# Matmuls with unread results in front of five TensorE steps of the last chain

## The edit

A helper issues a number of matmuls of a 128 x 128 bf16 identity by 512 columns of the up weights into PSUM bank 5. Nothing reads that bank afterwards. They are issued 7, 2, 7, 9 and 2 at a time, ahead of five steps of the last two tiles' sequence.

```diff
+            def keep_busy(count):
+
+                for _ in range(count):
+                    mm(ps[:, 5, :], identb[:, :], wupq[:, 0, :])
+
...
             context(last, T - 1, G - 1)
             ffn(T - 2, 8)
             merge_group(T - 1, 3)
+            keep_busy(7)
             ffn(T - 1, 5)
+            keep_busy(2)
             ffn(T - 1, 6)
             ffn(T - 2, 10)
             ffn(T - 1, 7)
             ffn(T - 1, 8)
             ffn(T - 2, 11)
             ffn(T - 2, 12)
+            keep_busy(7)
             ffn(T - 1, 10)
+            keep_busy(9)
             ffn(T - 1, 11)
+            keep_busy(2)
             ffn(T - 1, 12)
```

## The computation

```python
def act_quant(x, bits):
    qb = float(2 ** (bits - 1) - 1)
    scale = qb / jnp.clip(jnp.max(jnp.abs(x), axis=-1, keepdims=True), EPS, None)
    q = jnp.clip(jnp.round(x * scale), -qb, qb) / scale
    ...
def hbitlinear(x, w, bits):
    xq = act_quant(fwht(x), bits)      # Walsh-Hadamard transform, then 8-bit rounding per token
    wq = weight_quant(w)               # ternary weights
    return jnp.einsum('bsd,fd->bsf', xq, wq)
h = hbitlinear(hidden_states, w_up, ACT_BITS)     # 256 -> 512
h = jnp.square(jax.nn.relu(h))
return hbitlinear(h, w_down, ACT_BITS)            # 512 -> 256
...
x = _layernorm(x + _L0_ffn_ref(x, ...))
```

## Where the time went without the edit

| what | before |
| --- | --- |
| median of 3 runs | 512.59 us (511.55 to 515.33) |
| profiled execution, its own time | 515.37 us |
| its span | 513.6 us |
| mean granted TensorE clock | 0.922 |
| PE busy | 412.5 us (80%) |
| DVE busy | 391.2 us (76%) |
| ACT busy | 295.3 us (58%) |
| POOL busy | 216.1 us (42%) |

### One profiled run, no edit

How to read it: one execution, slowest core, us unless ns; L and a number is a source line. 1 busy time by engine, 2 the same in 40 slices (tenths; PEclk the granted TensorE clock), 3 DMA queues, 4 the chain that set the end, 5 groups by cost and what they waited for, 6 DMA issues and landing times.

```text
span 513.6 us, 11539 instructions
## 1 busy us (share of the span) xinstructions
PE 412.5 (80%) x4148; PEld 336.5 (66%) x4148; DVE 391.2 (76%) x744; ACT 295.3 (58%) x699; POOL 216.1 (42%) x157
## 2 busy tenths in 40 slices
PE   3988962765785838779989999999999999995742
PEld 1435631645574738658878888888888888884531
DVE  0876878996999987998485477878787887874564
ACT  2535997795999978996034353544535353543420
POOL 1400005994979794978323332422324132420100
PEclk9989995696989989999999999999999999998865
DMA  8960364114301241011300000000000000000000
GB/s 282 359 279 13 131 197 133 31 38 97 114 31 38 63 158 40 23 41 43 128 1 4 11 3 1 23 3 0 20 0 20 0 20 0 20 0 1 20 1 21
DMA packets 18659, 30.94 MB, mean 60 GB/s; under 512 B 2113, under 2 KB 11713, under 8 KB 17921
## 3 DMA queue, kind: packets, MB, share of 16 engines
q1 hardware_dynamic: 18624, 30.49, 18.0%
HBM read 24.16 MB, written 6.32 MB: 59 GB/s over the span
## 4 chain that ended last, share of the span: by engine, by line
PE 56%; DVE 15%; ACT 12%; issue 10%; DMA 5%; POOL 1%; SPq 1%; DVEq 0%; POOLq 0%; ACTq 0%
PE ps L437 46%; PE ps L559 5%; ACT hc L923 4%; PE ps L670 3%; ACT ps L915 3%; DVE reg_b L1343 2%; DMA ud_t<-ud_dram 2%; DVE ps L1336 2%; DVE reg_b L1277 1%; DMA xw<-x_fm 1%; DVE reg_b L1230 1%; ACT reg_b L895 1%; DMA reg_a<-rope_q 1%; POOL reg_b L1136 1%; PE ps L711 1%
## 5 line engine op out<-in xcount | busy, mean ns | idle before, releaser
L1136 POOL TENSOR_TENSOR reg_b<-reg_c,reg_a 128x1024 f32<-128x1024 f32 x56 | 130.4, 2369 | 61.4 <-DVE reg_c L1282 61.2
L1159 POOL TENSOR_TENSOR reg_b<-reg_b 128x768 f32<-128x768 f32 x32 | 57.9, 1810 | 118.3 <-DVE reg_b L1415 118.3
L437 PE MATMUL ps<-x1T,Mw 128*128 (+1 forms) x768 | 93.1, 278 | 1.0 <-DVE reg_b L1415 1.0
L437 PEld LDWEIGHTS ps<-x1T,Mw 128*128 128x128 f32 x768 | 88.3, 192 | 3.7 <-issue 1.7
L559 PE MATMUL ps<-ident,hc 128*128 128x128 f32 x456 | 70.7, 301 | 16.8 <-ACT hc L923 15.5
L923 ACT ACTIVATE hc<-reg_b,bc 128x512 f32<-128x512 f32 x96 | 69.0, 719 | 17.2 <-PE ps L559 13.9
L559 PEld LDWEIGHTS ps<-ident,hc 128*128 128x128 f32 x456 | 57.2, 155 | 27.6 <-ACT hc L923 24.7
L1343 DVE SCALAR_TENSOR_TENSOR reg_b<-reg_c,bc,ps 128x512 f32<-128x512 f32 x96 | 70.1, 735 | 0.0
L915 ACT ACTIVATE ps<-reg_b 128x512 f32<-128x512 f32 x112 | 65.7, 593 | 7.5 <-POOL reg_b L1136 7.5
L1336 DVE TENSOR_TENSOR ps<-ps,reg_b 128x512 f32<-128x512 f32 x80 | 54.7, 689 | 9.1 <-ACT ps L915 9.1
L1141 POOL TENSOR_TENSOR small<-small 128x1 f32<-128x1 f32 x24 | 13.3, 555 | 95.4 <-DVE small L1361 95.4
(11 more groups left out here) (150 smaller groups left out, 701.6 us busy)
## 6 DMA issues: line engine op xcount, KB each, us to landing
reg_a<-a_dram SPq DMA_DIRECT2D x4, 1024.0 KB, 7.6
Mw<-w_o SPq DMA_DIRECT2D x1, 2048.0 KB, 15.7
ud_dram<-reg_b SPq DMA_DIRECT2D x4, 512.0 KB, 4.3
zs_dram<-x1T SPq DMA_DIRECT2D x4, 512.0 KB, 3.7
ud_t<-ud_dram SPq DMA_DIRECT2D x8, 256.0 KB, 3.0
zs_t<-zs_dram SPq DMA_DIRECT2D x8, 256.0 KB, 2.7
xw<-x_fm SPq DMA_DIRECT2D x2, 512.0 KB, 7.1
mring<-w_q SPq DMA_DIRECT2D x4, 256.0 KB, 4.0
```

The lines of the kernel that those rows point to most:

```text
L437: return pe.matmul(o, l, r, start=start, stop=stop)
L1136: pool.tensor_tensor(dA[:, g % RING], delta_r[:, bass.ds(t, 1), :].to_broadcast([P, SA, DI]), Abc[:, g * SA:(g + 1) * SA, :], ALU.mult).th ...
L1159: pool.tensor_tensor(rq[:, g % 2].rearrange("p a c n -> p (a c n)"), pc[:, g % 2].rearrange("p a c n -> p (a c n)"), psn[:, g % 2].rearran ...
```

## Measured

| what | before | after |
| --- | --- | --- |
| median of 22 runs each, measured together | 513.65 us (511.55 to 516.95) | 511.46 us (509.14 to 516.06) |
| profiled execution, its own time | 515.37 us | 511.37 us |
| its span | 513.6 us | 509.6 us |
| mean granted TensorE clock, profiled execution | 0.922 | 0.934 |
| PE busy | 412.5 us (80%) | 418.7 us (82%) |

A forecast was written before the change was run, and what follows sets the result against it. Bound: alternating TensorE and VectorE chains in the last 25 us, mostly at half clock. Savings of 0.3 + 0.2 + 0.65 + 0.3 + 0.5 = 1.95 us, less overruns, give 1.5 us net: 511.1 us, range 509.3 to 513.2 us.

The forecast's parts named there:

- The bound: Last 25 us: feed-forward chains of the last two tiles alternate between TensorE and VectorE; short matmuls mostly at half clock.
- The clock: Tail waits: 27 added matmuls of 512 columns keep the clock up; steps 5, 6, 10, 11 and 12 save 1.95 us.
- The size: Whole change: 1.95 us saved, less 0.4 us and some 0.1 us of small overruns, 1.5 us net.
- the price of a matmul: Each 512-column filler: about 0.52 us at half clock, about 0.26 us at full clock, an estimate.
- the 0.5 us taken off for overruns: Waits: 0.4 us for seven half-clock fillers ahead of step 10, and some 0.1 us of small overruns.
- The limit that the prediction set: The whole half-clock stretch can give back only about 2 us, 0.4% of the run.
- Step 6: Four instructions of the last tile's feed-forward take 0.71 instead of 1.04 us, counted as 0.3 us.
- Steps 5, 11 and 12: Last tile's feed-forward: step 5 saves about 0.2 us, steps 11 and 12 about 0.3 and 0.5 us.
- The other side: Tail: clock stays at 0.50, fillers overrun every wait, and the time is 515.3 us; chance one in eight.

## Afterwards

### Why the prediction was right

The measured cause of the gain is the granted clock of TensorE in the last 25 us: the fillers hold or raise it to 1.00 where it was 0.50, and the short matmuls between the waits, which lie on the chain to the end, run faster. From the last attention merge to the last matmul it took 25.06 us before and 22.60 us after, 2.46 us less, as much as the measured difference in time of 0.46% (2.4 us of 513.65 us, with an interval of 1.2 to 3.4 us). With the fillers cut from 512 columns to 64, the same number at the same places, the gain in time was gone (ratio 1.0016, clock 0.50 from 494 us to the end, the last Hadamard step 2.08 us as before). With 18 more full-size fillers in three other waits the clock was 1.00 from 461 us to the last matmul and the ratio fell to 0.9914 (0.9880 to 0.9947).

The steps named below are those of the last tile's feed-forward on TensorE: 5 transposes, 6 multiplies by the Hadamard matrix, 10 does so again behind the up projection, 11 transposes, 12 multiplies by the down weights. The fillers stood in groups of 7, 2, 7, 9 and 2 ahead of them.

- The bound. That the two last feed-forward chains alternate between TensorE and VectorE, and that TensorE's short steps at half clock lie on the path, was right. The waits ahead of steps 5, 10, 11 and 12 still ended with the same VectorE or ScalarE instruction, the step behind the second group began no later, and each step that got shorter brought the end forward by about its own saving.
- The clock. That filling the waits keeps it up was right: it was 1.00 from 477 to 494 us, 0.50 for some 3.4 us, and 1.00 again from before step 10. It is no matter of one place. In the traces the stretch from the last merge to the last matmul got shorter by 0.90 and 0.88 us in two executions with the groups ahead of steps 5 and 6 alone, by 1.26 us with the last three groups alone, and by 0.85 us with the seven ahead of step 10 alone. The times resolve only the last three groups (ratio 0.9972, 0.9955 to 0.9989); 0.9 us is too little for them.
- The size. The prediction was 1.5 us net, and the traces show 2.46 us; the forecast time, 511.1 us, was close to the 511.46 us measured partly because the kernel before measured 513.65 us in 22 runs and not the 512.59 us of the first three, which is luck: 1.5 us off 513.65 us would have been 512.15 us. The term that was mis-sized was the price of a matmul, which was read as a row's duration divided by its count. At full clock rows of 2, 6, 7, 8 and 9 fillers took 0.59, 1.46, 1.67, 1.89 and 2.11 us: 0.21 to 0.22 us for each more, and some 0.17 us that comes once per row, so that the quotient is too high for short rows. By that division a filler at half clock was put at 0.52 us and the seven of them at 3.6 us, late by 0.4 us. With the last three groups alone, where all seven ran at half clock, a row of six of them took 2.77 us, some 0.43 us each if the same 0.17 us is taken off, and they left 0.28 us of the wait. No group was late, so that the 0.5 us taken off for overruns was not lost. The limit that the prediction set, that the whole half-clock stretch can give back only about 2 us, was too low as well: the change gave back 2.46 us, and with the clock at 1.00 throughout it was 2.88 us.
- The single steps. Four matmuls of step 10's shape took 0.71 us at full clock, so its eight were put at 1.4 us and its gain at 0.65 us; they took 1.16 us, down from 2.08, a gain of 0.92 us. Step 6 was put at 0.3 and gained 0.50 us. Steps 5, 11 and 12 came near the forecast, with 0.17, 0.22 and 0.42 us for 0.2, 0.3 and 0.5. The 0.17 us of step 5 is in part chance: in the four traces without fillers of 512 columns ahead of it, it took 0.60, 0.44, 0.44 and 0.69 us, as the clock fell after it, in it or before it. Left out of the sum was the step 11 of the tile before the last, which has no filler ahead of it and gained 0.22 us, since the clock fell only behind it.
- The other side. The case in which the clock stays at 0.50 and every group overruns, at 515.3 us, did not come about. Fillers of 64 columns left the clock at 0.50, but they were also too short to be late, so that what an overrun costs was not measured.

The Trainium skill, in "TensorE: Matmul & The Clock Gate", section "Wait — 56ns, not 53.3ns?", puts matmuls of 512 columns 426.7 ns apart at 1.2 GHz and 215.7 ns at 2.4 GHz. The traces agree: at full clock each further filler added 0.21 to 0.22 us to a row. At half clock seven would by these figures take 3.0 us, an estimate, and they fitted into the wait of 3.26 us. Its rule for a waiting TensorE, that the engine falls back to the slow clock and starts the next burst cold (section "HAM oscillation — how this bites in real kernels"), fits these traces. Before the change TensorE waited 3.16 us ahead of step 5 at 1.00, and the clock fell at about 488.2 us, just as that step ran; in the execution with the seven fillers alone it fell at about 486.8 us, in the same wait, and step 5 took 0.69 us in place of 0.44.

What stays open: 1.56 us of the difference between the two profiled spans lie ahead of the changed code. The comparison of 22 runs with 22, 2.4 us, has no need of them, and the last merge began at 480.06 to 484.82 us in the traces of kernels that are all the same up to there. Each split by steps rests on one execution of a kernel, two for the fillers ahead of steps 5 and 6.

### What to carry to other kernels

Where short matmuls and waits for other engines take turns on the critical path, look up the granted clock of that very stretch, not the mean (0.92 here): 2.9 us of 25 us were lost to it, as the stretch took 22.18 us with the clock at 1.00 throughout. Matmuls with unread results can give it back. Here they had 512 columns each, ended before the wait that they were put into, and wrote a bank that nothing read at that time; the same number with 64 columns gave nothing. Take a matmul's price from the distance between starts or from a long row, not from a short row's duration divided by its count.

### What the runs showed of the hardware

- When the clock falls and rises does not follow from the program alone. The same four transposes, 3.00 us behind the start of the same row, took 1.11 us in one execution of a kernel and 0.66 us in another of the same kernel. The stretch around them, from the transposes of the down projection to the last merge, took 16.4 to 17.5 us in seven traces of kernels in which it was the same.
- Transposes on TensorE follow the clock too: four of bf16, 128 x 128, took 0.61 us at clock 0.50 and 0.40 us at 1.00. The Trainium skill says in "TensorE: Matmul & The Clock Gate", section "Part 4: PE-mode transpose", that the full clock doesn't engage for transposes; in these traces they ran at it once other matmuls had kept it up. Whether transposes alone would raise it, no run here shows.
- Steps do not halve with the clock: eight f32 matmuls of 128 columns went from 2.08 to 1.16 us and four bf16 ones of 256 columns from 1.04 to 0.61 us, which leaves 0.24 and 0.18 us of a row, an estimate from these durations, that does not hang on the clock.
